# Two blocks of adaptive transformer: values in other banks, a shorter opening, and new orders on four engines

## What was changed

`warm_up(16)` becomes `warm_up(6)`; the first adaptive products have 8 columns each, not 8 copies of them; the first adaptive weights and the layer-0 key and query weights are laid out in two contiguous halves, keys loaded ahead of queries, each half with its own semaphore. The values of A0 and B0 go to `b_mlp`, those of A1 and B1 to `b_turn`; the waits follow. The lists of TensorE, ScalarE, VectorE and GpSimd are in another order (those of TensorE and VectorE are shown). The adaptive rows of ada2 are computed before the first scores, values stand between or ahead of keys and queries, and `mlp_out_hi(0)` stands among the work of the next unit. The arithmetic is the same.

```diff
@@ -86,7 +86,7 @@
 ROWS_EACH = 32
 
 
-COPIES = 8
+COPIES = 1
 
 SCALE_AT = {(0, 0): ("ada1", 0), (0, 1): ("ada2", 0), (1, 0): ("c0", 2), (1, 1): ("c2", 0)}
 SHIFT_AT = {(0, 0): ("ada1", 2), (0, 1): ("ada2", 2), (1, 0): ("c0", 0), (1, 1): ("c1", 2)}
@@ -129,7 +129,7 @@
             return {**held, "w1": [sb(f"w1{l}{h}", [P, 2, C, MLP // 2], F32R) for h in ("hi", "lo")],
                     "w2": [sb(f"w2{l}{h}", [P, HC, H], F32R) for h in ("hi", "lo")]}
 
-        whole = {n: sb(f"w{n}", [P, C, 2 * H]) for n in WHOLE}
+        whole = {n: sb(f"w{n}", [P, 2, C, H] if n == "qk0" else [P, C, 2 * H]) for n in WHOLE}
 
         weights = [split_weights(0)]
 
@@ -205,7 +205,7 @@
             return b_hid[1][:, :] if u is B0 else att(1, 0)
 
         def values_bank(u):
-            return b_mlp[:, :] if u is B0 else att(1, 1)
+            return b_turn[:, :] if u.layer else b_mlp[:, :]
 
         def mlp_out(u, t):
 
@@ -218,7 +218,7 @@
             k_mm q_mm v_mm k_done q_done kheads_act kheads_dve vpairs_done score_mm topped shifted exp_done
             pt_mm pt_done pv_mm inv_done y_done y_turned y_taken wo_mm gate_bias0 base0 gated0 res0
             w1_mm h_f32 h_hi h_lo_pool h_lo_dve w2_mm gate_bias1 base1 gated1 res1""".split()
-        names += [f"in_{n}" for n in PIECES] + ["in_scale", "in_shift"]
+        names += [f"in_{n}" for n in PIECES] + ["in_scale", "in_shift", "in_k0", "in_q0"]
         s = {n: ctx.enter_context(nc.semaphore(f"s_{n}")) for n in names}
 
         def await_unit(eng, name, u, per=1, k=1):
@@ -268,6 +268,8 @@
             return ap.bitcast(F32)
 
         def staged(name):
+            if name == "qk0":
+                return whole[name][:, :, :, :].rearrange("p h c n -> p (h c n)")
             if name in WHOLE:
                 return whole[name][:, :, :].rearrange("p c n -> p (c n)")
             if name in EARLY:
@@ -332,8 +334,13 @@
 
             def load_first(half, name):
 
-                sp.dma_start(by_half(staged(SOON))[:, :, half * H:(half + 1) * H],
-                             by_half(pieces[PIECES.index(SOON)])[:, :, half * H:(half + 1) * H]).then_inc(s[name], 16)
+                sp.dma_start(by_half(staged(SOON))[:, half, :], by_half(pieces[PIECES.index(SOON)])[:, half, :])\
+                  .then_inc(s[name], 16)
+
+            def load_keys_or_queries(half, name):
+
+                sp.dma_start(by_half(staged("qk0"))[:, half, :], by_half(pieces[PIECES.index("qk0")])[:, half, :])\
+                  .then_inc(s[name], 16)
 
             def gates_out():
 
@@ -365,7 +372,8 @@
 
             load_x(0)
             sp.dma_start(consts[:, :], consts_in).then_inc(s["const_in"], 16)
-            load_first(0, "in_scale"); load_first(1, "in_shift"); load_piece("qk0"); load_piece("vo0"); load_x(1)
+            load_first(0, "in_scale"); load_first(1, "in_shift"); load_keys_or_queries(1, "in_k0")
+            load_keys_or_queries(0, "in_q0"); load_piece("vo0"); load_x(1)
             for at in MASK_ROWS:
                 sp.dma_start(mask8[at, :], mask).then_inc(s["mask_in"], 16)
             load_piece("ada2"); load_piece("w10a")
@@ -415,10 +423,11 @@
 
             def chunk_products(bk, first, number):
 
-                w = by_half(staged(SOON))
+                w = staged(SOON).rearrange("p (h c n) -> p h c n", h=2, c=C)
                 for j in range(first, first + number):
                     for k in range(C):
-                        mm = pe.matmul(bk[:, j * COPIES * B:(j + 1) * COPIES * B], w[:, k, j * P:(j + 1) * P],
+                        mm = pe.matmul(bk[:, j * COPIES * B:(j + 1) * COPIES * B],
+                                       w[:, j // C, k, j % C * P:(j % C + 1) * P],
                                        cond[:, k, 0:B].unsqueeze(1).broadcast_to([P, COPIES, B]),
                                        start=(k == 0), stop=(k == C - 1))
                 return mm
@@ -441,6 +450,7 @@
                     pe.wait_ge(s["const_in"], 16)
 
                     pe.wait_ge(s["scale_read"], 1)
+                    await_unit(pe, "vpairs_done", A0, per=2, k=2)
                 else:
                     pe.wait_ge(s["silu"], 1)
 
@@ -463,6 +473,10 @@
                 await_unit(pe, f"xn{w}", u, per=T, k=T)
                 pe.wait_ge(s["const_in"], 16)
                 at = TURNS.index((w, u))
+                if (w, u) == (0, B1):
+                    await_unit(pe, "vpairs_done", A1, per=2, k=2)
+                if (w, u) in ((1, A1), (1, B1)):
+                    await_unit(pe, "vpairs_done", B1, per=2, k=2)
                 if at:
 
                     pe.wait_ge(s["scaled"], at)
@@ -472,7 +486,7 @@
 
             def keys_or_queries(u, which, bk, done):
                 if u.layer in PLAIN:
-                    pe.wait_ge(s[f"in_qk{u.layer}"], 16)
+                    pe.wait_ge(s["in_k0" if which else "in_q0"], 16)
                     await_unit(pe, "mod0", u)
                 else:
                     await_lo(pe, f"qk{u.layer}")
@@ -480,7 +494,7 @@
                 for c in range(C):
                     a, o = which * H + c * P, bk[:, c * G:(c + 1) * G]
                     if u.layer in PLAIN:
-                        mm = whole_product(o, C, lambda k: whole[f"qk{u.layer}"][:, k, a:a + P],
+                        mm = whole_product(o, C, lambda k: whole["qk0"][:, which, k, c * P:(c + 1) * P],
                                            lambda k: mod[0][u.stream][:, k, :])
                     else:
                         w = weights[u.layer]["qk"]
@@ -504,13 +518,15 @@
                 keys_or_queries(u, 0, queries_bank(u), "q_mm")
 
             def values(u):
+                if u.layer:
+                    pe.wait_ge(s["scaled"], TURNS.index((0, u)) + 1)
+                    if u is B1:
+                        pe.wait_ge(s["gated0"], 1)
+                else:
+                    pe.wait_ge(s["scale_read"], 1)
                 if u is B0:
-
-                    pe.wait_ge(s["scale_read"], 1)
                     pe.wait_ge(s["ada_read"], 1)
-                else:
-
-                    await_last(pe, "y_taken", u, per=T)
+                    await_unit(pe, "vpairs_done", A0, per=2, k=2)
                 pe.wait_ge(s[f"in_vo{u.layer}"], 16)
                 await_unit(pe, "mod0", u)
                 for g in range(GB):
@@ -531,7 +547,6 @@
                         await_unit(pe, "k_done", u, per=C, k=C)
                     else:
                         await_unit(pe, "q_done", u, per=C, k=C)
-                        await_unit(pe, "vpairs_done", u, per=2, k=2)
                 await_last(pe, "y_taken", u, per=T, k=t + 1)
                 for r in range(RT):
                     rows_ = slice(64 * r, 64 * r + 2)
@@ -548,9 +563,6 @@
 
                     await_last(pe, "y_taken", u, per=T, k=1)
                 else:
-                    if u is not B0:
-
-                        await_unit(pe, "vpairs_done", u, per=2, k=2)
                     await_last(pe, "y_taken", u, per=T)
                 masked = u.layer == 0
                 for c in range(C):
@@ -590,6 +602,8 @@
 
                 if t == 0:
                     pe.wait_ge(s["scaled"], TURNS.index((1, u)))
+                    if u.layer:
+                        await_unit(pe, "vpairs_done", u, per=2, k=2)
                 await_unit(pe, "y_taken", u, per=T, k=t + 1)
                 for k in range(C):
                     mm = pe.matmul(b_turn[:, t * H:(t + 1) * H], ytf[:, k, t * P:(t + 1) * P],
@@ -648,27 +662,27 @@
                     if u is B1 or t == T - 1:
                         mm.then_inc(s["w2_mm"], 1)
 
-            warm_up(34); turn_normed(0, A0); first_scale(); first_shift(); warm_up(16); keys(A0); queries(A0)
-            values(A0); turn_normed(0, B0); mask_product(0, A0); scores(0, A0); adaptive("ada2"); mask_product(1, A0)
-            scores(1, A0); keys(B0); queries(B0); turn_probs(0, 0, A0); turn_probs(0, 1, A0); turn_probs(1, 0, A0)
-            turn_probs(1, 1, A0); turn_rows("ada2"); weighted(0, A0); weighted(1, A0); turn_y(0, A0); values(B0)
-            turn_y(1, A0); attention_out(0, A0); attention_out(1, A0); mask_product(0, B0); scores(0, B0)
-            adaptive("c0"); turn_rows("c0"); mask_product(1, B0); scores(1, B0); turn_normed(1, A0)
-            turn_probs(0, 0, B0); turn_probs(0, 1, B0); adaptive("c1"); weighted(0, B0); turn_probs(1, 0, B0)
-            turn_rows("c1"); turn_probs(1, 1, B0); adaptive("c2"); hidden(0, A0); turn_y(0, B0); weighted(1, B0)
-            hidden(1, A0); turn_y(1, B0); attention_out(0, B0); attention_out(1, B0); hidden(2, A0); turn_rows("c2")
+            warm_up(34); turn_normed(0, A0); first_scale(); first_shift(); warm_up(6); keys(A0); values(A0)
+            queries(A0); mask_product(0, A0); adaptive("ada2"); turn_normed(0, B0); mask_product(1, A0); scores(0, A0)
+            scores(1, A0); keys(B0); turn_rows("ada2"); queries(B0); turn_probs(0, 0, A0); values(B0)
```

(96 more changed lines are left out.)

## The computation

```python
# layer 0 (layer 1 differs: silu(c) @ Wc + bc gives shift, scale and a gate for each branch,
# q is divided by DH, each branch is multiplied by its gate)
def _adaln(x, cond, W, b):
    scale, shift = jnp.split(cond @ W.T + b, 2, axis=-1)
    return _layernorm(x) * (1.0 + scale[:, None, :]) + shift[:, None, :]
normed = _adaln(x, cond, w_adaln1, b_adaln1)            # x: 64 sequences x 64 tokens x 256
q, k, v = normed @ wq.T + bq, normed @ wk.T + bk, normed @ wv.T + bv   # 16 heads of 16
scores = jnp.einsum('blhd,bmhd->bhlm', q, k) / sqrt(16)  # masked by key_padding_mask
x = x + jnp.einsum('bhlm,bmhd->blhd', softmax(scores), v).reshape(B, L, D) @ wo.T + bo
normed = _adaln(x, cond, w_adaln2, b_adaln2)
x = x + gelu(normed @ w1.T + b1) @ w2.T + b2             # 256 -> 1024 -> 256
```

## Where the time went without the edit

| | before |
|---|---|
| median of 3 runs | 136.24 us |
| profiled execution: time / span of slowest core | 136.18 / 134.4 us |
| TensorE matmul busy | 123.1 us, 92% |
| VectorE / ScalarE / GpSimd busy | 83.3 / 78.7 / 67.9 us |
| weight load of TensorE | 107.8 us |
| mean granted clock of TensorE, this core | 0.974 |
| chain that ended last | PE 55%, issue 14%, DVE 13%, ACT 8%, DMA 5%, POOL 3% |

### Profiler output for the unedited kernel

One profiled execution on the slowest core, in us unless ns is written; L12 is line 12 of the kernel. 1 busy time (PEld: TensorE's weight loads), 2 busy tenths in 40 slices (PEclk: granted clock), 3 DMA queues, 4 the chain that ended last, 5 costly groups with the idle time before them and its releaser, 6 DMA issues.

```text
span 134.4 us, 3265 instructions; the slowest of 8 cores (132.9 to 134.4 us)
## 1 busy us (share of the span) xinstructions
PE 123.1 (92%) x1262; PEld 107.8 (80%) x1262; DVE 83.3 (62%) x170; ACT 78.7 (59%) x146; POOL 67.9 (51%) x94
## 2 busy tenths in 40 slices
PE   7979999999669999999999999899499899999990
PEld 6878857897357898999999699687379779989990
DVE  0622699472998544578575696887996427960223
ACT  3000898996736789923559967506337986218800
POOL 4200249726494176774695002008999043967590
PEclk9999999999977999999999999999869999999999
DMA  3699999999300400404000000002000000004002
GB/s 108 140 276 311 301 318 283 290 289 324 143 2 10 154 0 0 155 21 149 0 0 5 0 0 5 0 7 74 5 0 0 0 5 2 0 0 132 29 0 78
DMA packets 5623, 12.15 MB, mean 90 GB/s; under 512 B 584, under 2 KB 3432, under 8 KB 5608
## 3 DMA queue, kind: packets, MB, share of 16 engines
q1 hardware_dynamic: 5608, 11.94, 29.4%
HBM read 11.40 MB, written 0.54 MB: 89 GB/s over the span
## 4 chain that ended last, share of the span: by engine, by line
PE 55%; issue 14%; DVE 13%; ACT 8%; DMA 5%; POOL 3%; SPq 1%; ACTq 0%; DVEq 0%; POOLq 0%
PE b_hid L395 9%; PE b_mlp L636 6%; PE b_att L561 6%; DMA stage<-in_pieces 5%; PE b_hid L399 4%; PE b_att L568 4%; PE b_mlp L645 4%; PE b_att L580 3%; PE b_turn L595 3%; PE b_hid L387 3%; PE b_att L387 3%; DVE kheads L906 2%; PE b_turn L406 2%; DVE htlo L971 2%; ACT probt L724 1%
## 5 line engine op out<-in xcount | busy, mean ns | idle before, releaser
L755 ACT ACTIVATE hid<-b_hid,consts 128x256 f32<-128x256 f32 x32 | 13.4, 470 | 8.0 <-PE b_hid L399 6.2
L1054 POOL TENSOR_TENSOR htlo<-hid,hthi 128x256 fp32r<-128x256 f32 x16 | 11.5, 738 | 11.2 <-ACT hthi L761 11.2
L718 ACT ACTIVATE prob<-prob 128x512 f32<-128x512 f32 x16 | 9.5, 628 | 4.9 <-DVE prob L918 4.9
L561 PE MATMUL b_att<-kheads,qt 64*64 64x256 f32 x128 | 9.7, 431 | 2.4 <-DVE kheads L906 2.0
L699 ACT ACTIVATE kt<-b_att,consts 128x256 f32<-128x256 f32 x6 | 2.5, 467 | 16.0 <-PE b_att L387 11.8
L971 DVE TENSOR_TENSOR htlo<-hid,hthi 128x512 fp32r<-128x512 f32 x8 | 6.9, 867 | 7.7 <-ACT hthi L761 7.7
L1019 POOL TENSOR_TENSOR rstd0B<-var_eps0B,minus_half 128x2 f32<-128x2 f32 x2 | 1.4, 697 | 20.1 <-DVE var_eps0B L867 20.1
L724 ACT ACTIVATE probt<-b_att 128x512 f32<-128x512 f32 x16 | 8.6, 601 | 4.0 <-PE b_att L568 3.9
L911 DVE TENSOR_REDUCE top<-b_att 128x16 f32<-128x1024 f32 x8 | 9.7, 1212 | 1.3 <-PE b_att L561 1.3
L918 DVE TENSOR_TENSOR prob<-b_att,top 128x512 f32<-128x512 f32 x16 | 10.3, 681 | 0.1
L761 ACT ACTIVATE hthi<-hid 128x512 fp32r<-128x512 f32 x16 | 10.0, 632 | 0.4
(11 more groups left out here) (160 smaller groups left out, 365.0 us busy)
## 6 DMA issues: line engine op xcount, KB each, us to landing
stage<-in_pieces SPq DMA_DIRECT2D x8, 512.0 KB, 13.6
ring<-in_pieces SPq DMA_DIRECT2D x5, 512.0 KB, 21.7
wvo<-in_pieces SPq DMA_DIRECT2D x2, 512.0 KB, 15.0
gate<-gates_dram SPq DMA_DIRECT2D x8, 128.0 KB, 3.2
row<-in_rows SPq DMA_DIRECT2D x1, 640.0 KB, 17.0
stage<-in_pieces SPq DMA_DIRECT2D x2, 256.0 KB, 5.7
wqk<-in_pieces SPq DMA_DIRECT2D x1, 512.0 KB, 7.1
xinA<-in_x SPq DMA_DIRECT2D x1, 256.0 KB, 3.0
```

Source lines behind the costliest of these rows:

```text
L561: mm = pe.matmul(att(t, r)[64 * j:64 * j + 64, c * HT * S:(c + 1) * HT * S], qt[rows_, c, b], kheads[rows_, c, :, b], start=not masked, st ...
L755: act.activation(hid[:, jp % 2, e, :], b_hid[jp % 2][:, e * G:(e + 1) * G], ACT.Gelu, bias=c_(f"b1{u.layer}", 2 * jp + e)).then_inc(s["h_f ...
L1054: op = pool.tensor_tensor(ht[1][:, j, :], hid[:, jp % 2, e], raw(ht[0][:, j, :]), ALU.subtract)
```

## Measured

Run time went up by 0.63%.

| | before | changed |
|---|---|---|
| median of 17 runs | 137.22 us | 138.21 us |
| ratio, 95% interval | | 1.0063 [1.0035, 1.0092] |
| profiled execution: time / span of slowest core | 136.18 / 134.4 us | 138.21 / 136.4 us |
| spans of the eight cores in it | 132.9 to 134.4 us | 133.5 to 136.4 us |
| TensorE busy / mean clock, slowest core | 123.1 us / 0.974 | 124.8 us / 0.975 |

The change made the kernel 0.6% slower (interval 0.35% to 0.92%). Some executions in which a die runs at a lower clock are left out of the ratios; in experiments 3, 4 and 7 such a clock, 0.83 over the whole span on two or more cores, came in most executions and is told of there.

The account below looks back on a forecast made before the run. TensorE, busy for 92% of the span, was taken to bound the kernel. Terms -0.65 - 1.4 + 0.9 - 0.4 + 1.0 = -0.55 us, and a little more from the clock, gave 135.4 us, range 133.2 to 137.4 us.

Parts of the forecast that it names:

- the sum: Whole kernel: -0.65 - 1.4 + 0.9 - 0.4 + 1.0 = -0.55 us, and a little more from the clock.
- The keys start at 11.1 us instead of 11.78: Opening: fewer warm-up products, then the wait for modulated rows; keys 0.7 us earlier, which does not reach the first scores.
- moving the ada2 product ahead of them takes 0.65 us off the path: Opening: first scores wait for VectorE's masked key copies (17.02 to 18.29 us); the ada2 product ahead of them saves about 0.65 us.
- 1.4 us won between the halves of layer 0: Layer 0, first to second half: scores, mask and adaptive products stand before the waits for VectorE, 1.4 us won.
- 0.9 us lost where the values of B0 no longer cover the turn of y: Layer 0, A0: turn of y left uncovered, 0.9 us lost, estimated from the same pattern uncovered in layer 1.
- The clock recovers in 33 to 45.5 us: Layer 0, TensorE clock 0.86 in 33.0 to 45.5 us: fewer gaps let it recover, a little more gain.
- A1 wins 0.4 us from values first: Layer 1, A1: values placed first fill about 0.4 us of waits.
- In B1 the 2.0 us wait stays: Layer 1, B1: key copies start at 93.29 us, after VectorE normalises A1, so the 2.00 us wait stays.
- The second turn of probabilities loses 1 us uncovered: Layer 1, B1: it waits for a VectorE subtraction at 101.27 us or later, nothing to fill; about 1 us lost.
- The way to the slower side: Uncovered turns of y and probabilities: clock 0.86 for some 10 us behind each, 138 us; slower by over 2%: chance 0.09.

Follow-up runs that it names:

- experiments 3: Kernel before with the whole new opening (six warm-up products, 8 columns, weights in halves), lists and banks otherwise old: 147.21 us, 6 runs, no ratio.
- 4: Kernel before with one edit, the first adaptive products 8 columns wide instead of 64: 148.15 us, ratio 1.083 [1.075, 1.092].
- 7: The changed kernel unchanged, run beside the same with 64 columns on one chip: 146.56 us (138.16 to 147.58, 6 runs).

## Looking back

### Why the prediction was wrong

The prediction said 135.4 us, in a range of 133.2 to 137.4 us, which is 0.8 us faster than the 136.24 us it started from. Measured was 138.21 us beside 137.22 us, slower by 0.6% [0.35%, 0.92%], and outside the range. Of the 2.8 us between 135.4 and 138.21 us, 0.8 us are the gain that did not come, 1.0 us is the loss that came, and 1.0 us lies in the time of the kernel before, 136.24 us as the median of three runs and 137.22 us as that of seventeen.

**The main cause.** The first adaptive products, cut from 64 to 8 columns, let TensorE's granted clock fall in the opening on some of the eight cores, and the slowest core is the time. With 64 columns put back and nothing else changed the kernel took 137.11 and 136.94 us (ten runs each, on two chips). With 8 columns it took 138.21 us, and on the second of these chips 138.16 and 139.01 us in the two runs in which no core was at 0.83 throughout: 1.1 us and more. (The other four runs there took 146.5 to 147.6 us, told of at the end.) On a core that falls the clock is 0.75 in 10.1 to 16.8 us, the eight key products take 2.99 to 3.61 us instead of 1.97 us, and the core ends 1.5 to 2.3 us above the median of those whose clock held (one core, with the old lists, 0.6 us). Of the core spans behind the measured ratio 45 of 112 are over 135.5 us; with 64 columns put back it is 4 of 160. Over all profiled executions 11 of 40 cores with 8 columns show this fall, with six as with sixteen warm-up products, and none of 40 cores with 64 columns (the kernel before and three others, one of them profiled twice).

The narrow products alone do not decide it. All eleven cores that fell had waited 0.3 to 1.0 us, for the normalised rows or for the first weights, just ahead of or between the narrow products. Of the other 29 cores with 8 columns nine had a wait there, of 0.2 to 0.8 us, and twenty had none that the profile shows. With 64 columns such waits, up to 1.95 us, brought no fall. That narrow products together with a wait make the fall is thus how the traces read; no run changed the wait by itself.

**The second cause.** The new lists and banks cost time instead of saving it. With the opening kept equal (six warm-up products, 64 columns, halved loads) the old lists took 136.75 us, ratio 1.0018 [0.9972, 1.0064] to the kernel before, and the new ones 137.11 and 136.94 us on two chips, ratios 1.0053 [1.0020, 1.0085] and 1.0066 [1.0032, 1.0099]. These intervals overlap, so in the time of the slowest core the 0.2 to 0.4 us between them are not certain; the median of all core spans, 133.5 us against 134.3 us, shows the cost clearly. Most of it arises at once: in the profiled executions the old lists start the keys at 11.1 us and end the attention output of A0 at 32.8 us, the new ones at 10.9 and 33.5 us (medians of eight cores). Which of the lists or banks costs it was not tried by itself.

How the measured 1.0 us divides stays open, as the two costs add up to more. By the ratios to the kernel before alone (1.0063 with 8 columns, 1.0053 and 1.0066 with 64) the columns would cost nothing. But the kernel before took 137.22 us beside the changed one, against 136.40 to 136.83 us in the three other comparisons, while the changed kernel took about the same elsewhere; the comparison on one chip shows the cost of the columns, from two runs with 8 of them.

Point by point:

- *The first adaptive products, narrowed from 64 to 8 columns, have no term in the sum.* This is the step that failed first: they were put at nothing without a reason, and they cost 1.1 us and more by the clock that the keys behind them get.
- *The keys start at 11.1 us instead of 11.78.* Right: 11.07 us on the slowest core.
- *The first scores wait for VectorE's key copies until 18.29 us, so moving the ada2 product ahead of them takes 0.65 us off the path.* This step failed, and it was the opening's whole gain. On the slowest core of the kernel before the copies do end last, at 18.29 us, but TensorE had reached that place almost at the same time:

```profile
17.92 0.39 PE L539 MATMUL b_att<-mask_add,seq_rows 2*128 2x512 bf16 x2
...
18.39 1.09 PE L561 MATMUL b_att<-kheads,qt 64*64 64x256 f32 x16
```

  On core 2 they are done at 16.46 + 1.27 = 17.73 us, and the scores start at 18.29 us without a wait for them:

```profile
16.46 1.27 DVE L906 TENSOR_SCALAR kheads<-kt,consts 128x512 f32<-128x512 f32 x3
...
18.29 1.10 PE L561 MATMUL b_att<-kheads,qt 64*64 64x256 f32 x16
```

  From keys to scores TensorE's own list takes 6.45 us on the four cores that do not wait; the other four, the slowest among them, take 0.15 to 0.54 us more. With the keys 0.6 us earlier on the old lists (six warm-up products, 64 columns, halved loads) it is 0.2 to 1.4 us more on five cores and nothing on three. So the gap that was to be filled is there on some cores only, and the new list puts more than the 0.65 us of the ada2 product into it: from keys to scores it takes 7.92 to 7.96 us on the six cores whose clock held, 1.5 us more than the 6.45 us. On core 2 that is 0.6 us for the ada2 product, 0.3 us for the second mask product, 0.34 us in which the product that now shares the values' bank waits for ScalarE to empty it, and 0.2 us by which keys and queries take longer apart than in one row. Scores to attention output then gives back 0.3 us (15.0 to 14.7). On the median core the end of this stage came 0.3 us later (33.6 instead of 33.3 us), not 0.65 us earlier.
- *1.4 us won between the halves of layer 0, 0.9 us lost where the values of B0 no longer cover the turn of y.* The loss was oversized and the gain did not come. The uncovered turn of y is one wait of 0.44 us. On core 2 the wait of 1.04 us for `xn` is gone and that of 1.04 us for `ada_rows` became two of 0.2 us, but a wait of 0.93 us for the exponentials of B0 took their place, with one of 0.2 us. From the attention output of A0 to that of B0 core 2 took 17.45 us before and 17.74 us after.
- *The clock recovers in 33 to 45.5 us.* Right in kind: four of eight cores had 0.86 there before and took 18.7 us for that stage, none has it after, and all take 17.7 us. It helps the slow cores of before and not the fast ones, which fits that the new lists cost the time, set by the slowest core, less (0.2 to 0.4 us) than the median core (0.8 us).
- *A1 wins 0.4 us from values first.* Wrong in sign. MLP of A0 to MLP of B0 went from 19.5 to 19.9 us. The wait ahead of the scores of A1 fell from 0.34 to 0.24 us, but the hidden products of B0 are slower: the first 36 take 4.59 us instead of 4.34, the next 12 take 1.67 instead of 1.43 (the new lists with 64 columns, core 5, beside the kernel before, core 2). The last of them now stand closer to the GELU that frees their bank; that this is the reason was not tried by itself.
- *In B1 the 2.0 us wait stays.* Right: 1.99 us after. *The second turn of probabilities loses 1 us uncovered.* Wrong: the stage takes 21.9 us both times on core 2, though its clock in 94 to 108 us was 0.88 before and 1.00 after. TensorE's clock does not set this stage: in the changed kernel a core at 0.88 and one at 1.00 there take 21.8 us both.
- *The way to the slower side: uncovered turns of y and of probabilities add gaps, the clock falls to 0.86 behind each, and that gives 138 us.* That the measured 138.21 us is close to it is luck. The clock did fall, but not there: in 33 to 45.5 us, behind the turn of y, it is 1.00 on all cores, and in 94 to 108 us, around the probabilities of B1, it is 0.88 on four cores and 1.00 on four, where all had 0.88 before. The fall came in the opening, with the narrow products. The wait of 0.38 us ahead of the keys is there on cores whose clock held as well, and is missing where sixteen warm-up products stand before the keys and a core still fell.

The Trainium skill, in "TensorE: Matmul & The Clock Gate", Part 1, says that the array's clock is either 1.2 or 2.4 GHz and that a monitor of how busy it has been recently chooses, and that the same kernel meets it at a varying phase. This trace agrees: the same eight products take 1.97 us or up to 3.61 us from core to core of one execution, and the 0.75 of the slowest core is a mean over a stretch with both levels, 1.00 until 11 us and from 16 us, 0.50 from 12 to 15 us.

### What to carry to other kernels

A product that looks too wide for its result can be holding the clock: narrowing the first products saved nothing (eight take 0.96 us with 8 columns and 1.00 us with 64, and their weight loads 0.97 us both times), and cost up to 1.6 us in the eight key products behind them. Before crediting a moved instruction, check on the engine's own timeline, on more than one core, that it is waiting at that place and for how long; what is put ahead beyond that gap delays what follows. With eight cores, look at the granted clock of each in each stage: a change can be decided by the two whose clock fell.

### What the runs showed of the hardware that was not expected

The granted clock has a third level here, beside the 0.50 and 1.00 of the opening. With 8 columns on the old lists 10 of 11 executions had two or more cores at 0.82 to 0.83 over the span, at 0.81 from about 16 us on, and took 146.4 to 150.2 us; on the new lists four of six did on one chip, and none of 21 elsewhere. With 64 columns the same chips showed it in one of 47 runs of the kernel before and in none of 40 runs of the three other kernels. Why sixteen narrow products between 7 and 10 us bring it is open; the runs show only that it comes with them. It is no part of the measured 0.6%, since none of the seventeen runs there had it; on the chip that showed it the changed kernel took 146.5 to 147.6 us in four of six runs, beside 136.40 us of the kernel before.

The same page of the Trainium skill (Part 1, under "Seeing it yourself") tells of a peak-current limit that takes a whole die to 13/16 of the clock, 0.8125, once three of its cores run dense products. The level agrees with the 0.81 here. What brings it does not: all eight cores are busy with products in every kernel here, and with 64 columns it came in one of 87 runs. Nor does its reach: it came in pairs, cores 4 and 5 at 0.83 beside 6 and 7 at 0.97 on the same die, and, in another execution, cores 2 and 3 at 0.83 beside 0 and 1 at 0.99. By the measurement a pair of cores falls, not the die.
